# Attention step of a transformer block: eight matmuls without a consumer left out

### What does this kernel compute?

```python
# B, T, C = 512, 32, 128; H, hs = 4, 32; E, K = 8 experts, top 2
h = layer_norm(x, ln1_w, ln1_b)
q, k, v = (einsum('btc,hcs->bhts', h, W) for W in (Wq, Wk, Wv))
wei = softmax(where(causal, einsum('bhts,bhus->bhtu', q, k) * C ** -0.5, -1e30))
attn = einsum('bhtu,bhus->bhts', wei, v)
x = x + concat_heads(attn) @ Wo + bo
nx = layer_norm(x, ln2_w, ln2_b)
noisy = nx @ Wr + br + noise * softplus(nx @ Wn + bn)
router_out = softmax(noisy kept at its top 2)
non_skip = sigmoid(nx @ Wsk + bsk) <= 0.5
expert_out = sum_e router_out[e] * (relu(nx @ W1[e] + b1[e]) @ W2[e] + b2[e])
return where(non_skip, x + expert_out, x)
```

### What was edited?

The eight matmuls at the head of each live attention step are no longer issued, and their constant tile and its memset are gone. All waits, and all other work on every engine, stay as they were.

```diff
-        filler = sb("filler", [P, 2 * P], BF16)
...
-            def keep_clock(times):
-
-
-                for _ in range(times):
-                    nc.tensor.matmul(ps[:, 0, 2 * P:4 * P], ones[:], filler[:], start=True, stop=True)
-
             def step(t, par):
...
                     apart(pe, (s_k_copied, n + 1),
                               (s_oT_made, n - 1),
                               (s_s_less, n))
-                    keep_clock(8)
                     for h in range(H):
                         nc.tensor.matmul(ps[:, h, 0:P], ident16[:], mask16[:].rearrange("p j t -> p (j t)"),
                                          start=True, stop=False)
...
-            g.memset(filler[:], 1.0)
```

### What did one profiled run look like?

How to read it: one execution, slowest core, us unless ns; L and a number is a source line. 1 busy time by engine, 2 the same in 40 slices (tenths; PEclk the granted TensorE clock), 3 DMA queues, 4 the chain that set the end, 5 groups by cost and what they waited for, 6 DMA issues and landing times.

```text
span 841.5 us, 32036 instructions
## 1 busy us (share of the span) xinstructions
PE 608.7 (72%) x11268; PEld 467.6 (56%) x11268; DVE 590.0 (70%) x2270; ACT 490.1 (58%) x979; POOL 411.0 (49%) x479
## 2 busy tenths in 40 slices
PE   0578889989989898898987215999999999710000
PEld 0356766766667676675756213777777777600000
DVE  3366777777787777877766553788777788527887
ACT  2448576776776767667665414888888888500000
POOL 3000756666565756666564770466666666530000
PEclk9889999999999999998978656999999999855555
DMA  9763231322313223131743437676677776239997
GB/s 93 230 192 101 66 96 56 94 63 89 94 56 92 64 86 94 59 93 59 145 123 93 148 122 268 206 234 228 226 231 240 243 242 236 74 104 293 298 295 227
DMA packets 164172, 127.32 MB, mean 151 GB/s; under 512 B 38050, under 2 KB 142595, under 8 KB 164128
## 3 DMA queue, kind: packets, MB, share of 16 engines
q1 hardware_dynamic: 127264, 90.00, 36.4%
q10 hardware_dynamic: 24576, 20.98, 8.5%
q0 software_dynamic: 12288, 15.77, 5.9%
HBM read 73.86 MB, written 62.78 MB: 162 GB/s over the span
## 4 chain that ended last, share of the span: by engine, by line
PE 49%; ACT 12%; DVE 12%; issue 11%; DMA 7%; ACTq 3%; POOL 2%; DVEq 1%; SPq 1%; POOLq 0%
PE ps L505 7%; DMA out<-z 5%; PE ps L529 5%; ACT z L682 4%; PE ps L542 4%; PE ps L545 3%; PE ps L632 3%; PE ps L554 3%; PE ps L633 3%; PE ps L634 3%; PE ps L644 3%; PE ps L645 3%; PE ps L646 3%; PE ps L512 2%; PE ps L603 2%
## 5 line engine op out<-in xcount | busy, mean ns | idle before, releaser
L1131 POOL DMA_INDIRECT expert_rows<-pay,rows_of x256 | 253.7, 991 | 226.6 <-ACT pay L759 81.5
L1143 POOL DMA_INDIRECT expert_results<-z,words x128 | 136.1, 1063 | 105.7 <-DVE z L1023 74.4
L1037 DVE TENSOR_TENSOR hlo<-h,hhi 128x512 fp32r<-128x512 f32 x128 | 89.8, 702 | 45.6 <-ACT hhi L793 43.9
L791 ACT ACTIVATE h<-ps,w1x 128x512 f32<-128x512 f32 x128 | 88.2, 689 | 35.1 <-PE ps L634 30.8
L682 ACT ACTIVATE z<-xres,shift,rstd 128x128 f32 (+1 forms) x256 | 102.0, 482 | 1.8 <-DVE shift L855 1.5
L793 ACT ACTIVATE hhi<-ps,w1x 128x512 fp32r<-128x512 f32 x128 | 87.1, 681 | 0.0
L542 PE MATMUL ps<-hT,wq 128*128 128x512 f32 x64 | 48.8, 855 | 42.7 <-ACT hT L714 42.7
L698 ACT ACTIVATE log_var<-var_eps 128x8 f32<-128x8 f32 (+1 forms) x36 | 7.5, 208 | 112.0 <-DVE var_eps L844 87.6
L554 PEld LDWEIGHTS ps<-pT,v_sb 32*32 32x32 f32 x4096 | 44.5, 107 | 46.5 <-issue 44.6
L529 PE MATMUL ps<-kT,qT 32*32 32x32 f32 x4096 | 58.0, 200 | 6.3 <-issue 1.8
L644 PE MATMUL ps<-hhi,w2x 128*128 128x512 f32 x128 | 56.8, 444 | 4.2 <-issue 4.2
(11 more groups left out here) (150 smaller groups left out, 1402.5 us busy)
## 6 DMA issues: line engine op xcount, KB each, us to landing
w1x<-split_weights SPq DMA_DIRECT2D x33, 514.0 KB
w2x<-split_weights SPq DMA_DIRECT2D x33, 512.5 KB, 4.7
expert_results<-zeros SPq DMA_DIRECT2D x32, 512.0 KB
pay<-expert_rows SPq DMA_DIRECT2D x33, 264.0 KB, 3.5
xres<-in_r_x SPq DMA_DIRECT2D x32, 256.0 KB, 2.9
split_weights<-w2x ACTq DMA_DIRECT2D x16, 512.0 KB
hhi<-expert_results SPq DMA_DIRECT2D x32, 256.0 KB, 3.8
hlo<-expert_results SPq DMA_DIRECT2D x32, 256.0 KB, 3.9
```

The costliest lines, as they stand in the source:

```text
L791: nc.scalar.activation(h32[:, c % 2], ps[:, c, :], ACT.Relu, bias=b1_c).then_inc(s_h32_made, 1)
L1037: ev.tensor_tensor(hlo[:, c], h32[:, c % 2], hhi[:, c].bitcast(F32), ALU.subtract).then_inc(s_h_lo, 1)
L1131: g.indirect_dma_start(rows, bass.IndirectOffsetOnAxis(ap=rows_of[:, odd, k * J + j:k * J + j + 1], axis=0), pay[:, odd, k, j, :], None, b ...
L1143: g.indirect_dma_start(results, bass.IndirectOffsetOnAxis(ap=words[:, slot, j:j + 1], axis=0), yrow[slot][:, j, :], None, bounds_check=K * ...
```

### What were the times without the change?

| | |
|---|---|
| time, median of 3 | 845.84 us (844.49 to 845.9) |
| profiled execution, own time | 843.46 us |
| its span | 841.5 us |
| busy PE / DVE / ACT / POOL | 608.7 / 590.0 / 490.1 / 411.0 us |
| mean granted clock of PE over the span | 0.865 |
| chain that ended last, by engine | PE 49%, ACT 12%, DVE 12%, issue 11%, DMA 7% |

### What was expected?

In attention it took the chain to alternate between PE and the VectorE and ScalarE loop making normalised rows. From 845.8 us, 12 gained and 19 lost to clock drops gave about 852 us, range 832 to 872.

### What happened to the run time?

Change in run time: +0.57%.

The changed kernel took 850.04 us (median; 847.64 to 852.99) beside 845.84 us: ratio 1.0057, 95% interval 1.0029 to 1.0085. On a second occasion it took 846.83 us beside 840.69 us: 1.0083 (1.0054 to 1.0111). It is slower, by little.

A forecast was written before the change was run, and what follows sets the result against it.

The forecast's parts named there:

- 27 us of removed work: Attention stage: eight matmuls a step cover 0.85 us of a fast step, 27 us in 32 steps.
- longer wait for hT: Fast attention step: 0.75 us of the freed time becomes longer PE wait, growing from 0.95 to about 1.8 us.
- A step at full clock gains about 0.1 us: Fast attention step: about 0.1 us gained, since the VectorE and ScalarE loop was as late as PE.
- The mean step is 0.7 us over a fast one: Attention steps: mean 13.4 us, 0.7 above the fast one, put down to stretches at 1.2 GHz.
- one costs about 1.2 us: Each added clock drop in attention: about 1.7 us of PE, freed time absorbing 0.5 at most; counted at 1.2 us.
- Late steps gain 0.6 us: Attention steps at the lower clock, where PE leads: missing work saves some 0.6 us in half the steps.
- all gains make 12 us: Attention stage: 0.6 us in half the steps and 0.1 us in the others, about 12 us gained.
- One slow step in two becomes one in one: Attention stage: about one clock drop a step in place of one in two; 16 more, 19 us lost.
- The two terms: Attention stage: about 12 us gained from removed PE work, against 19 us lost to more clock drops.
- the two mechanisms: Attention stage: freed PE time becomes a wait for hT, 0.95 to about 1.8 us; more clock drops lose 19 us.
- The rule of one drop a step: Attention stage: with the wait grown to about 1.8 us, about one clock drop is expected in every step.

### Why was the prediction right, and where its terms were off?

The main cause of the slower time is TensorE's clock. With the eight matmuls left out PE spends more of each step waiting, and more steps have a stretch at 1.2 GHz: 19 of 27 in place of 14, and 99.0 us in place of 64.8 at the lower level over the whole attention pipeline. Every execution whose clock is on record agrees: the mean granted clock was 0.832 to 0.846 in the 16 without them, and 0.854 to 0.874 in those with them. Against that stands little gain: of the 0.87 us that the eight took of a step at full clock, 0.23 us came back, since the loop of VectorE and ScalarE was nearly as long as PE's work already.

That full-size matmuls near PE's wait for hT (the normalised rows, transposed, which ScalarE makes and from which PE makes q and k) hold the clock, and what the clock is worth, two kernels show that differ in nothing but the width of eight matmuls put into that wait. With 128x128 of the array in use no step of the 27 lost clock and the kernel took 827.2 us beside 842.5 us (ratio 0.9837); with 32x32 of it in use, for the same 1.04 us, 18 of 27 steps did and it took 844.9 us (ratio 1.0023). With four wide ones there it was 9 of 27 and 830.8 us beside 840.7 us (ratio 0.9879).

The Trainium skill, page "TensorE: Matmul & The Clock Gate", section "A second HAM failure mode: psum-queue depth-cycling", tells of a kernel whose PE idles briefly and often between groups of matmuls, so that its clock goes to and fro between its two levels. By that rule, the trace agrees: PE's waits for hT are mostly 0.9 us with the eight and 1.4 to 1.9 us without them, and the granted clock goes between 0.5 and 1.0 and is never anything else.

Point by point, the forecast in short and then what was measured:

- Of 27 us of removed work most turns into a longer wait for hT. Right. PE's idle time ahead of q grew from 42.7 to 68.0 us, by 25.3 us.
- A step at full clock gains about 0.1 us. Too small, though little hangs on it: it went from 12.78 to 12.55 us, a gain of 0.23 us.
- The mean step is 0.7 us over a fast one because of slow stretches, and one costs about 1.2 us. Right: the mean step was 0.6 us over one at full clock (13.39 and 12.78 us), and steps with one took 13.96 us before and 13.79 us after, 1.18 and 1.24 us more than those without.
- Late steps gain 0.6 us, and all gains make 12 us. Too large. Steps with a slow stretch gained 0.17 us (0.26 us where the clock fell for no longer than before; it stayed low about twice as long in 4 steps of 19, and before in 1 of 14), and at the old counts 13 x 0.23 + 14 x 0.17 make about 5 us.
- One slow step in two becomes one in one, 16 more, 19 us. Too large by about the same factor. Of the 27 steps 5 more were slow, and 5 x 1.24 us are 6.2 us; the first four steps, which also had more low clock, and their start lost another 1.6 us.

The two terms were both oversized, by about two or more, and their errors largely cancelled. That the time came so near is in part luck: +7 us was the forecast difference of 12 and 19 (845.8 - 12 + 19 is 852.8, and 852 was given), and the medians came out 4.2 us (ratio 1.0057) and 6.1 us (ratio 1.0083) longer. The sign and the two mechanisms, the longer wait and the lost clock, were right. The rule of one drop a step was the weak step. It took the longer wait for a sure loss of clock; in the profiled execution 8 steps in 27 went through waits of 1.45 to 1.83 us without one, as in the step at 300.9 us, where PE waited 1.60 us and q still ran at full clock (1.12 us).

The single executions give the sizes a second time, as an estimate. Over the 31 executions of the kernel before that were timed beside the experiments, a straight line through time and mean clock has 3.9 us more for each 0.010 less of clock (3.6 and 4.7 us on the two occasions by themselves). Leaving the eight out took 0.026 of clock (0.867 to 0.841), which comes to about 10 us lost. As the medians are 6.1 us apart, about 4 us were gained.

How the eight held the clock was not settled by the argument either. Put back at the head of the step with 32x32 of the array in use they gave a mean clock of 0.865, against 0.867 with full-size ones and 0.841 with none. So at that place they helped mainly, it seems, by taking up PE's time: the scores and the transposes came later, and PE's idle time ahead of q was 42.2 us in all with narrow ones and 42.7 with full-size ones, but 66.3 to 68.0 with none. That the shorter wait is what kept the clock was not tried by itself. They paid for it with PE time in the steps where PE was late. The kernel with narrow ones was still 0.45% slower (0.11% to 0.8%) than with full-size ones, and its trace shows where that can come from: from the router logits to the mask PE needed 1.93 us in place of 1.74, up to 6 us in 32 steps, while the medians are 3.4 us apart.

The profiled executions show less of the loss than the medians. Of the 4.2 us between their spans 1.9 us lie behind the last attention step, in work that the change doesn't touch, and in a second profile of the changed kernel that stretch took 393.9 us, the same as before. And the first profile of the changed kernel caught the one of seven executions that had the highest clock (0.846, median 0.837), so 19 slow steps and 99.0 us are rather few for it: the second profile, at 0.840, has 20 slow steps and 109.2 us at the lower level.

### What carries over to other kernels?

Ask of a filler in which gap it stands. The same eight matmuls were worth 0.6 to 0.8% ahead of the work, where they cost PE's time, and a further 1.6% in the wait for another engine, where they took idle time of PE alone (0.87 us of it was still left in a typical step) and kept the array at work just ahead of the place where most falls of the clock began (without them, 17 of 19 within 1 us of the start of q's matmuls, which end that wait). Before PE's work is cut, look at whether another engine's loop is as long: what is cut then becomes a wait, and here the wait was paid for at the lower clock by the matmuls behind it.

### What did the runs show of the hardware?

- Busy time of PE didn't tell what the clock would be: 313.9 us busy of 342 went with a granted clock of 0.91, and 302.7 us with 1.00, the one with 32x32 fillers in the gap and the other with 128x128 ones. Part of the longer busy time is itself due to the lower clock, but the eight took 1.04 us at full clock in both.
- Executions of one kernel differ in how much clock they lose: ten of the kernel with narrow matmuls at the head ran from 839.5 to 850.8 us at mean clocks of 0.875 to 0.852. A single profile of such a kernel can mislead: the one of that kernel has 19 slow steps of 27, as many as with none, while its median clock is 0.865 to 0.841 with none.
- A change of the matmuls' width went with lost PE time: the eight started 0.10 us later behind the router logits, and the mask 0.10 us later behind the eight, when the eight used 32x32 of the array and the others 128x128 (1.93 us in place of 1.74 for the whole).
